# A pipelined mixer loop: rank counting a step later, sums of squares ahead of i, second half's scan first on VectorE

**Profile.** One profiled execution on the slowest core, in us unless ns is written; L12 is line 12 of the kernel. 1 busy time (PEld: TensorE's weight loads), 2 busy tenths in 40 slices (PEclk: granted clock), 3 DMA queues, 4 the chain that ended last, 5 costly groups with the idle time before them and its releaser, 6 DMA issues. The chain is left out here.

```text
span 1076.8 us, 23649 instructions
## 1 busy us (share of the span) xinstructions
PE 836.9 (78%) x6272; PEld 624.1 (58%) x6273; DVE 719.0 (67%) x2039; ACT 465.0 (43%) x826; POOL 504.4 (47%) x460
## 2 busy tenths in 40 slices
PE   4789888988888889887207999999999999992000
PEld 2345555545554545555206889889898898982000
DVE  4578878777788787786534555555555555552997
ACT  3366555545654555554104334433444344431331
POOL 1024766666667766676641333333333333332444
PEclk9799999999999999997558999999999999997555
DMA  4211122222221122122162333333333332324996
GB/s 138 86 54 54 40 93 80 89 83 89 87 93 66 67 83 88 59 74 84 50 206 75 94 98 86 94 94 98 85 91 97 97 85 92 98 78 141 339 348 215
DMA packets 82349, 112.18 MB, mean 104 GB/s; under 512 B 9280, under 2 KB 69184, under 8 KB 82320
## 3 DMA queue, kind: packets, MB, share of 16 engines
q1 hardware_dynamic: 69360, 76.31, 24.4%
q0 software_dynamic: 12960, 35.54, 9.1%
HBM read 63.88 MB, written 47.94 MB: 104 GB/s over the span
## 5 line engine op out<-in xcount | busy, mean ns | idle before, releaser
L1060 POOL DMA_INDIRECT expert_y<-arena x142 | 140.0, 986 | 280.3 <-ACT arena L1105 239.8
L1186 PE MATMUL bank<-arena,WEH 128*128 128x256 f16 x568 | 155.4, 274 | 0.2
L1187 PE MATMUL bank<-arena,WEH 128*128 128x256 f16 x568 | 155.4, 274 | 0.0
L1188 PE MATMUL bank<-arena,WEL 128*128 128x256 f16 x568 | 155.3, 273 | 0.0
L1202 PE MATMUL bank<-WEH,arena 128*128 x568 | 154.9, 273 | 0.0
L1204 PE MATMUL bank<-WEH,arena 128*128 x568 | 154.8, 273 | 0.0
L1203 PE MATMUL bank<-WEL,arena 128*128 x568 | 154.8, 273 | 0.0
L553 POOL DMA_INDIRECT sorted_x<-arena x128 | 128.1, 1001 | 44.4 <-issue 34.4
L1099 ACT ACTIVATE arena<-bank 128x512 f32<-128x512 f32 x142 | 84.8, 597 | 92.7 <-PE bank L1188 92.7
L903 PE MATMUL bank<-arena,WFH 128*128 128x512 f16 x256 | 97.3, 380 | 20.0 <-DVE arena L786 20.0
L1142 DVE TENSOR_SCALAR arena<-arena 128x512 f16<-128x512 f32 x142 | 60.6, 427 | 73.8 <-ACT arena L1099 69.7
(11 more groups left out here) (181 smaller groups left out, 2012.9 us busy)
## 6 DMA issues: line engine op xcount, KB each, us to landing
arena<-sorted_x SPq DMA_DIRECT2D x71, 258.0 KB, 3.0
arena<-expert_y SPq DMA_DIRECT2D x32, 512.0 KB, 5.6
X<-in_x SPq DMA_DIRECT2D x16, 512.0 KB, 4.8
arena<-in_w SPq DMA_DIRECT2D x16, 512.0 KB, 3.3
out_x<-X SPq DMA_DIRECT2D x16, 512.0 KB, 4.6
arena<-mod_rows SPq DMA_DIRECT2D x32, 128.0 KB, 5.4
arena<-mod_rows SPq DMA_DIRECT2D x16, 256.0 KB, 4.6
expert_y<-arena POOLq DMA_INDIRECT x142, 2.5
```

The source lines that it names most:

```text
L1060: pool.indirect_dma_start(expert_y, bass.IndirectOffsetOnAxis(ap=index[s][:, t:t + 1], axis=0), yo[s][:, t], None).then_inc(y_out[s].sem, 16)
L1186: nc.tensor.matmul(dst, WEH[:, cols], xh[s][:, m], start=m == 0, stop=False)
L1187: nc.tensor.matmul(dst, WEH[:, cols], xl[s][:, m], start=False, stop=False)
L1188: last = nc.tensor.matmul(dst, WEL[:, cols], xh[s][:, m], start=False, stop=m == M - 1)
```

**Starting point.**

| what | before |
|---|---|
| time, median of 3 runs | 1079.73 us (1076.63 to 1082.14) |
| the profiled execution: time / span | 1078.72 us / 1076.8 us |
| TensorE matmul busy | 836.9 us (78%) |
| VectorE busy | 719.0 us (67%) |
| ScalarE busy | 465.0 us (43%) |
| GpSimd busy | 504.4 us (47%) |
| one mixer step, from L772 at 261.76 us to L772 at 292.53 us | 30.77 us |
| f projection's first matmul (L903) in the second of these steps | 296.03 us |

**Reference program.**

```python
# mixer, for each of 16 sequences (T = 512, 256 channels)
i_raw, f_raw, g_raw = h @ Wi, h @ Wf, h @ Wg
i_raw = causal_depthwise_conv(i_raw, conv_i)      # 4 taps
f_raw = causal_depthwise_conv(f_raw, conv_f)
f = sigmoid(f_raw)
i = silu(i_raw) * (1 - f)
o_rec = scan(lambda h, fi: fi[0] * h + fi[1], (f, i))
rms = rsqrt(mean(o_rec * o_rec, axis=-1) + 1e-5)
o = (o_rec * rms * g_norm_weight * silu(g_raw)) @ Wo
x = x + ga * o
# routing and experts
h = layernorm(x) * (1 + cb) + sb
logits = (layernorm(h) * gamma + beta) @ gate_w.T
probs = softmax(logits); rw, sel = top_k(probs, 2)
out = sum over the two experts of rw * expert(h)
```

**Patch.** In TensorE's step the rank matmuls (L987 to L997) leave the end of the step, where they counted the sequence that was just routed (c), and stand behind the g projection of the next step, for the sequence then called d. The sums of squares (L940 to L948) come ahead of the i projection. On VectorE the second half's recurrence (gate and scan) comes ahead of the low halves of h, and the scaling of the sums of squares comes ahead of the row numbers. On ScalarE the second half's square comes ahead of both silu of g, and the first silu of g moves behind two of the four normalisations.

```diff
--- before.py
+++ after.py
@@ -625,8 +625,6 @@
                             xn_t.wait(act, a, m + 1)
                             nc.scalar.activation(hh[1 - s][:, m, HW - T:HW], tp[m][:], ACT.Copy,
                                                  scale=h_scale[:, m, bass.ds(a, 1)]).then_inc(h_hi.sem, 1)
-                    if has(b):
-                        silu_g(0)
                     if has(c):
                         off2_ok.wait(act, c)
                         rstd2.wait(act, c)
@@ -634,12 +632,13 @@
                         for j in range(J // 2):
                             normalise(j)
                     if has(b):
+                        square(b, 1)
+                        silu_g(0)
                         silu_g(1)
                     if has(c):
                         for j in range(J // 2, J):
                             normalise(j)
                     if has(b):
-                        square(b, 1)
                         for m in range(M):
                             u_ok.wait(act, b, m + 1)
                             o_ok.wait(act, b - 1)
@@ -730,6 +729,8 @@
                     last_routed = isinstance(t, int) and t == B
                     if last_routed:
                         clear_padding(0)
+                    if has(b):
+                        recurrence(b, 1)
                     if has(a):
                         projected.wait(dve, b - 1)
                         nc.vector.tensor_copy(hl[1 - s][:, :, 0:HW - T], pad_l[:, :, bass.ds(a, 1)].to_broadcast([P, M, HW - T])
@@ -740,7 +741,6 @@
                                                            hh[1 - s][:, m, HW - T:HW], ALU.mult,
                                                            ALU.subtract).then_inc(h_lo.sem, 1)
                     if has(b):
-                        recurrence(b, 1)
                         for m in range(M):
                             scanned.wait(dve, b, m + 1)
                             evac.wait(dve, b, 2 * M + m + 1)
@@ -750,6 +750,11 @@
                             u_hi.wait(dve, b, m + 1)
                             nc.vector.scalar_tensor_tensor(ul[:, m], sg[:, m], S, uh[:, m], ALU.mult,
                                                            ALU.subtract).then_inc(u_lo.sem, 1)
+                    if has(b):
+                        ssq_ok.wait(dve, b)
+
+                        nc.vector.tensor_scalar(v4, ssq, S2 * S2 / C, S2 * S2 * EPS, ALU.mult,
+                                                ALU.add).then_inc(rms_in.sem, 1)
                     if has(d):
 
                         counted.wait(dve, d)
@@ -766,11 +771,6 @@
                         slot_f.wait(dve, d)
                         scattered.wait(dve, d - 1)
                         nc.vector.tensor_copy(slots_b, slots_f).then_inc(slot_ok.sem, 1)
-                    if has(b):
-                        ssq_ok.wait(dve, b)
-
-                        nc.vector.tensor_scalar(v4, ssq, S2 * S2 / C, S2 * S2 * EPS, ALU.mult,
-                                                ALU.add).then_inc(rms_in.sem, 1)
                     if has(c):
                         normed2.wait(dve, c)
                         cs_in.wait(dve, c)
@@ -919,7 +919,7 @@
                                         for d in range(TAPS) for k in range(M)], begin, end)
 
                 def step(t, s):
-                    n, a, b, c = t + 2, t + 1, t, t - 1
+                    n, a, b, c, d = t + 2, t + 1, t, t - 1, t - 2
                     if has(a):
                         h2_sb.wait(pe, b - 2)
                         for m in range(M):
@@ -932,11 +932,17 @@
                         for m in range(M):
                             conv_ok.wait(pe, b, EDGE + m if m else EDGE - 1)
                             project(1, m, s)
-                    if has(a):
-                        h_lo.wait(pe, a)
-                        for m in range(M):
-                            evac.wait(pe, b, 2 * M + m + 1)
-                            project(0, m, 1 - s)
+                    if has(d):
+
+                        hot2_ok.wait(pe, d)
+                        score_in.wait(pe, d)
+                        for j in range(J):
+                            for i in range(j + 1):
+                                nc.tensor.matmul(ahead[:, j * E:(j + 1) * E], (before if i == j else ones16)[:],
+                                                 hot2[:, i], start=i == 0, stop=i == j)
+                        for j in range(J):
+                            last = nc.tensor.matmul(total, ones16[:], hot2[:, j], start=j == 0, stop=j == J - 1)
+                        last.then_inc(counted.sem, 1)
                     if has(b):
 
                         rms_in.wait(pe, b - 1)
@@ -946,6 +952,11 @@
                                 last = nc.tensor.matmul(ssq[:, j:j + 1], sq[:, m, j * P:(j + 1) * P], ones[:, 0:1],
                                                         start=m == 0, stop=m == M - 1)
                         last.then_inc(ssq_ok.sem, 1)
+                    if has(a):
+                        h_lo.wait(pe, a)
+                        for m in range(M):
+                            evac.wait(pe, b, 2 * M + m + 1)
+                            project(0, m, 1 - s)
                     if has(b):
                         u_lo.wait(pe, b)
                         for j in range(J):
@@ -984,18 +995,6 @@
                         last.then_inc(scored.sem, 1)
                     if has(a):
                         project_f(1, 1 - s, LEAD, M * TAPS)
-                    if has(c):
-
-                        hot2_ok.wait(pe, c)
-                        score_in.wait(pe, c)
-                        for j in range(J):
-                            for i in range(j + 1):
-                                nc.tensor.matmul(ahead[:, j * E:(j + 1) * E], (before if i == j else ones16)[:],
-                                                 hot2[:, i], start=i == 0, stop=i == j)
-                        for j in range(J):
-                            last = nc.tensor.matmul(total, ones16[:], hot2[:, j], start=j == 0, stop=j == J - 1)
-                        last.then_inc(counted.sem, 1)
-
                 steps(pe, step)
```

**Outcome.** The kernel now needs 1.1% more time.

The changed kernel takes 1090.95 us (1089.79 to 1091.63, 4 runs), the kernel before in the same comparison 1079.2 us: a ratio of 1.0114, 95% interval 1.0099 to 1.013. It is 11.8 us slower, where 45 us less was forecast.

What follows compares the result with a forecast made beforehand. The mixer was taken as bound by TensorE and VectorE taking turns, 30.8 us a loop. Starting f 3.8 us earlier, or 2.9 at a low clock, over about 14.5 steps gains 42 to 55 us: 1034 us, range 1022 to 1056.

Steps and rivals of the forecast that it cites:

- idle time ahead of the sums: TensorE before the sums of squares: a new wait for the second half's square, about 1.8 us, against 2.7 before.
- 1.7 us, partly hidden in the wait before f: If the clock drops after the thin work: i runs slow for about 1.7 us, gain 2.9 us a step.
- wait for nothing: TensorE behind g: rank matmuls of the step before, routing long done, need no wait and take 0.4 us.
- stay at its 17 us: Stretch from f to the end of routing: unchanged at 17 us, since its VectorE and GpSimd chain isn't touched.
- spare four: GpSimd in each mixer step: idled 7.9 us, so it can give up four.
- two things: Wait before the rank matmuls: 35.1 us over 13 steps, then 3.8 us of transposes and half of g at clock 0.55.
- strongest way to the slower side: Low clock from sums through i, output projection and most of f: over 5 us a step, near 1095 us; slower 0.04.

**Why the prediction was wrong.**

The main cause is that TensorE's way from the transposes to the next f projection took 18.3 us a step where 14.0 was forecast, for two reasons of about equal size. From the sums of squares to f it took 10.36 us instead of 8.1, because the idle time ahead of the sums was followed by the low clock (1.2 GHz) on the sums and the i projection, which the next f waits for. From the transposes to the sums it took 7.94 us instead of 5.9, because VectorE stood still for some 2.6 us behind a GpSimd instruction, which made both the ranks and the sums late. Runs took them out. With GpSimd's subtraction cut to 16 columns the stall was gone, the low clock largely stayed, and the kernel took 1074.11 us instead of 1090.95. With the idle time filled by matmuls that nobody reads it took 1068.08 us, and from sums to f 8.19 us; the stall was gone from all steps but one there too. With both edits it took 1066.83 us, so the two gains don't add.

- **The clock was priced too low.** The forecast had 1.8 us of idle time ahead of the sums, in place of 2.7 ahead of the ranks, and gave the low clock 1.7 us, partly hidden in the wait before f. The idle time was forecast well (2.4 us). Measured in one step (from 294.51 us): sums 3.6 us instead of 1.9 (from their start to i 3.4 instead of 1.85), i 3.9 instead of 2.6, about 3 us a step; only 0.8 of it was hidden, since the wait before f had no more than that to give. The low clock lasts longer, about 82 of the 380 us from 100 to 480 us against 34 in the kernel before, and it lies elsewhere, on work that others wait for instead of on the transposes and g. With the rank matmuls put back at the end of the step, the low clock fell on transposes and g again, and sums, i and output projection took 7.1 us instead of 9.95. That kernel took 1070.84 us, but the stall was absent there too, so this total is no price of the clock alone, and no run removed the low clock and kept the stall. The Trainium skill, page "TensorE: Matmul & The Clock Gate", section "What's actually happening", says that throttled is the default state and that activity releases it. The runs agree: with the wait filled the granted clock of sums and i was 1.00 in one step (284.2 to 289.0 us), against 0.58 in the changed kernel (294.5 to 301.8); in about every other step part of i was still slow.

- **The routing was taken as untouched.** The forecast let the ranks "wait for nothing" behind g and let the stretch from f to the end of routing stay at its 17 us. This step failed. In one step of each it took 16.3 us before (265.13 to 281.45) and 18.3 after (273.62 to 291.93), and the ranks waited 1.41 us. VectorE's last addition ahead of the ranks (L847) took 2.8 us instead of 0.19 in ten steps, and ended 0.06 us behind GpSimd's subtraction of 128x1024 (L591). With that subtraction cut to 16 columns it took 0.19 to 0.26 us and a step 29.19 us instead of 31.26: 1.3 us of that came back from transposes to sums, 0.8 from sums to f, where the low clock got shorter. Moved to an earlier place uncut, it stalled another small addition there (1.21 us). In the kernel before, the subtraction began some 2.0 us after L847 and never held it. The page "SBUF — State Buffer" of the Trainium skill, section "Who interferes with whom", has this rule: a VectorE instruction with two inputs in SBUF contends with a GpSimd instruction that reads SBUF, and the ports that they share are an exclusive lock. The traces agree in kind. L847 began 0.62 us before the recorded start of the subtraction and was held all the same; recorded times on GpSimd are rough, so the real start may lie earlier.

- **GpSimd was said to idle 7.9 us a step and to be able to spare four.** This step failed too, and as far as the traces show it is why even the repaired kernels stop halfway. The idle time lay in a loop: scaled sums, GpSimd's sequence up to the last scatter, its landing, the normalisations into the same buffer, the square behind them in ScalarE's queue, the sums again. In the kernel before the scatters had landed in time; at 29 us a step the normalisations waited for them 25 us in 12 of some 13 steps with the subtraction shortened, 31 us in 12 with the wait filled as well, and 24.5 us in 11 with only the ranks moved. With both edits sums to f took 8.15 us, as forecast, but transposes to sums 7.85 instead of 5.9. Five variants ended at 28.96 to 29.19 us a step, where 27.0 was forecast. In the one with the ranks put back the normalisations waited only 7.8 us; there the wait for L847 remained, so the like length of that one has another cause. No run took the wait for the scatters away by itself, so as a limit it is argued from the traces, not shown.

- **The first steps were left out.** They have little or no routing, so no wait for it that could be saved, yet the sums ahead of i still wait for the square: f of the second step starts at 92.1 us instead of 86.2. This is 5.9 of the 11.8 us, and with the ranks put back it was lost as well (92.9). With the rank matmuls moved alone it wasn't (86.0). Part of it is the clock again: from sums to f this step takes 10.30 us at a granted clock of 0.67 (81.78 to 92.08), and 7.01 us at 1.00 with both edits.

- **What held.** The rank wait did cost two things, and moving the ranks alone made the kernel 1064.74 us, 1.5% faster than before. The strongest way to the slower side that was named, a low clock from the sums on, was the right one in kind and nearly in time (1095 us), but with too small a chance. It mostly reached through i only, not through most of f; the stall and the first steps made up the rest, so that the time comes so near is partly luck.

**What to carry to other kernels.**

Idle time on TensorE has a place as well as a length: before it is moved, ask whether the work behind it, which may run at the low clock, is what others wait for. An engine's idle time is slack only if no loop through its waits comes back to it, and shifting engines by some microseconds brings together small VectorE and long GpSimd operations that never met in the profile before; list who will overlap whom in the new order. When a change has parts, time them apart: here each half gained 10 to 16 us and the sum lost 12.

**What was not expected of the hardware.**

- A VectorE addition of 128x32 was held for 2.6 us by a GpSimd subtraction of 2.13 us whose record starts 0.62 us later. While GpSimd issued scatters (L553), the same line took its 0.19 us.
- A copy can be held too. In the changed kernel a copy of 128x8 (0.14 us elsewhere) took 1.98 us, from 0.2 us after the subtraction's start to its end:

```profile
165.13 1.98 DVE L736 COPY arena<-pad_l 128x8 f16 x1
```

```profile
164.94 2.13 POOL L591 TENSOR_TENSOR WEL<-arena,WEH 128x1024 f32 x1
```

- The stall depended on a few tenths of a us. In the kernels that have the whole subtraction in its old place, the addition was held each time that the subtraction's record began 0.62 to 0.63 us after it (ten steps of the changed kernel, one with only TensorE's wait filled), and never when it began 0.96 us after it or later. Why the changed kernel's loop settles at just that distance, these runs leave open.
